# Softplus operands straight from PSUM, earlier spill of B and C, a longer loop body and a changed layer order in a fused vision and scan kernel

## What was changed

It has four parts. In the scan stage ScalarE now reads each convolution and each delta product twice from PSUM, once with Relu and once with Abs, where it read it once with Identity, took Abs of the copy later, and GpSimd took the maximum with zero. The product that gives B and C goes to bank 5 and to step 3, its copy to step 3 and its spill to step 5 (they were in steps 8, 9 and 10), and `xz2`, which shares the bank, goes from step 3 to step 5; `k_yn` goes from step 15 to step 0 of the next round. The loop holds 14 units in place of two. In the layer stage `p_res` comes behind the scores that follow it, `t_sq` ahead of the `norm` that it followed, and the query and key products swap banks, so that only the second of them has to wait for `t_done`.

```diff
@@ -369,10 +369,6 @@
                     yield "values", 0, i - 1, 0
                 if i == 0 and tail:
                     yield "values", -1, 3, 0
-                if i == 0 and prep:
-                    yield "p_res", 1, 0, 0
-                if i == 0 and fold:
-                    yield "fold", 0, 0, 0
                 if i == 1 and tail:
                     yield "t_proj", -1, 0, 0
                 if i == 2 and tail:
@@ -381,17 +377,21 @@
                     yield "p_sq", 2, 0, 0
                 if i < 2 and cur:
                     yield "scores", 0, i + 2, 0
+                if i == 0 and prep:
+                    yield "p_res", 1, 0, 0
+                if i == 0 and fold:
+                    yield "fold", 0, 0, 0
                 if cur:
                     yield "keys", 0, i, 1
                     yield "mrow", 0, i + 1, 0
+                if i == 1 and tail:
+                    yield "t_sq", -1, 0, 0
                 if i > 0 and cur:
                     yield "norm", 0, i - 1, 0
                 if i == 0 and tail:
                     yield "norm", -1, 3, 0
                 if i == 1 and prep:
                     yield "p_v", 1, 0, 0
-                if i == 1 and tail:
-                    yield "t_sq", -1, 0, 0
                 if i == 2 and prep:
                     yield "scores", 1, 0, 0
                 if i == 2 and tail:
@@ -573,10 +573,10 @@
                         done(pe, "p_squared", u)
                         pe.matmul(ps[:, 6, 0:T2], mean[:, :], sqp, start=True, stop=True).then_inc(sems["p_vared"], 1)
                     elif name == "p_qk":
+                        done(pe, "p_normed", u)
+                        pe.matmul(ps[:, 6, 0:T2], wq_f, y, start=True, stop=True)
                         done(pe, "t_done", shift(u, -3))
-                        done(pe, "p_normed", u)
-                        pe.matmul(ps[:, 5, 0:T2], wq_f, y, start=True, stop=True)
-                        pe.matmul(ps[:, 6, 0:T2], wk_f, y, start=True, stop=True).then_inc(sems["p_qk_mm"], 1)
+                        pe.matmul(ps[:, 5, 0:T2], wk_f, y, start=True, stop=True).then_inc(sems["p_qk_mm"], 1)
                     elif name == "p_v":
                         done(pe, "p_qk_out", u)
                         for b in range(2):
...
@@ -949,31 +949,32 @@
 
         NORMS = ("load", "n_sq", "n_var", "n_rs", "n_norm", "txt", "n_txt", "n_bias", "k_center", "k_sq", "k_var",
                  "k_rs", "k_norm", "k_res", "k_rs2", "k_yn")
-        CONV = ("xz0", "cv0", "xz1", "cv1", "su_abs", "su_relu", "su_exp", "su_ln", "su_err", "su_cor")
-        INNER = ("su3", "dt", "cvd", "xz2", "z_tanh", "z_half", "z_gate", "sd_abs", "sd_relu", "sd_exp", "sd_ln",
-                 "sd_err", "sd_cor", "sd3", "du", "dbc", "dbc_cp", "spill")
+        CONV = ("xz0", "cv0", "xz1", "cv1", "su_exp", "su_ln", "su_err", "su_cor")
+        INNER = ("su3", "dt", "cvd", "dbc", "dbc_cp", "spill", "xz2", "z_tanh", "z_half", "z_gate", "sd_exp",
+                 "sd_ln", "sd_err", "sd_cor", "sd3", "du")
         POST = ("gate", "f_center", "f_sq", "f_var", "f_rs", "f_norm", "f_1", "f_gelu", "f_2", "f_add", "f_T", "f_cp", "store")
-        BETWEEN = (("gate", "su3"),
+        BETWEEN = (("k_yn", "gate", "su3"),
                    ("k_res", "f_center", "dt", "n_sq"),
                    ("load", "cvd", "f_sq"),
-                   ("f_var", "xz2", "sd_abs", "f_rs"),
-                   ("n_var", "sd_exp", "sd_relu", "n_rs", "f_norm"),
-                   ("f_1", "sd_ln", "n_norm"),
+                   ("dbc", "f_var", "f_rs", "dbc_cp"),
+                   ("n_var", "sd_exp", "n_rs", "f_norm"),
+                   ("spill", "xz2", "f_1", "sd_ln", "n_norm"),
                    ("txt", "f_gelu", "z_tanh", "tables", "sd_err"),
                    ("z_half", "sd_cor", "sd3", "f_2", "n_txt", "n_bias"),
-                   ("dbc", "f_add", "z_gate", "du"),
-                   ("f_T", "xz0", "dbc_cp"),
-                   ("spill", "xz1", "f_cp", "cv0"),
+                   ("f_add", "z_gate", "du"),
+                   ("f_T", "xz0"),
+                   ("xz1", "f_cp", "cv0"),
                    ("k_center", "store", "cv1"),
-                   ("su_abs", "k_sq"),
-                   ("k_var", "su_exp", "su_relu"),
+                   ("k_sq",),
+                   ("k_var", "su_exp"),
                    ("su_ln", "k_rs", "su_err"),
-                   ("su_cor", "k_rs2", "k_norm", "k_yn"))
+                   ("su_cor", "k_rs2", "k_norm"))
         OFFSET = {**{c: 3 for c in NORMS}, **{c: 2 for c in CONV}, **{c: 1 for c in INNER}, **{c: -1 for c in POST}}
-        OFFSET["k_res"] = 2
+        OFFSET["k_res"] = OFFSET["k_yn"] = 2
         assert TAPS == 4 and NS == len(BETWEEN)
         assert sorted(NORMS + CONV + INNER + POST + ("tables",)) == sorted(c for cs in BETWEEN for c in cs)
         AHEAD, SPREAD = 2, 3
+        LAP = 7 if (PAIRS - 2) % 7 == 0 else 1
         SOFT = {"su": 0, "sd": 1}
 
         def real(u, d):
@@ -1006,15 +1007,17 @@
             run(first, ((c, 1, 0) for c in NORMS))
             run(first, ((c, 0, 0) for c in INNER))
             run(first, ((c, 1, 0) for c in CONV))
-            run(first, ((c, 2, 0) for c in NORMS if c != "k_res"))
+            run(first, ((c, 2, 0) for c in NORMS if OFFSET[c] == 3))
             run(first, (("spread", 0, n) for n in range(SPREAD)))
             run(first, (("ahead", 0, n) for n in range(AHEAD)))
             run(first, (("decay", 0, 0),))
             run(first, ticks3(norms=True, conv=True, inner=True, post=False))
-            with eng.Fori(0, PAIRS - 2) as it:
+            with eng.Fori(0, (PAIRS - 2) // LAP) as it:
                 at_block()
-                run((it, 1, it), ticks3(norms=True, conv=True, inner=True, post=True))
-                run((it + 1, 0, it + 1), ticks3(norms=True, conv=True, inner=True, post=True))
+                for j in range(LAP):
+                    q = it * LAP + j
+                    run((q, 1, q), ticks3(norms=True, conv=True, inner=True, post=True))
+                    run((q + 1, 0, q + 1), ticks3(norms=True, conv=True, inner=True, post=True))
             at_block()
             run(shift(last, -2), ticks3(norms=False, conv=True, inner=True, post=True))
             run(shift(last, -1), ticks3(norms=False, conv=False, inner=True, post=True))
...
@@ -1125,10 +1128,6 @@
                         passed(pool)
                         pool.tensor_tensor(images(hu(u), NT), images(hc)[:, :, 0:NT], images(skip)[:, :, 0:NT], ALU.add)
                         pool.tensor_tensor(tu(u), images(hc)[:, :, NT:S], images(skip)[:, :, NT:S], ALU.add).then_inc(sems["k_res"], 1)
-                    elif name in ("su_relu", "sd_relu"):
-                        done(pool, "sp_abs", u, SOFT[name[:2]])
-                        passed(pool)
-                        pool.tensor_scalar(flat(cv), flat(cv), 0.0, 0.0, ALU.max, ALU.add).then_inc(sems["sp_relu"], 1)
                     elif name == "z_half":
                         done(pool, "z_tanh", u)
                         passed(pool)
@@ -1144,7 +1143,6 @@
                         else:
                             done(pool, "m_decay", shift(u, -2), 2 * NS - 1)
                             dst = delta[:, par]
-                        done(pool, "sp_relu", u, SOFT[name[:2]])
                         done(pool, "sp_cor", u, SOFT[name[:2]])
                         passed(pool)
                         pool.tensor_tensor(flat(dst), flat(cv), lg, ALU.add).then_inc(sems[name[:2] + "_out"], 1)
@@ -1230,7 +1228,7 @@
                             pe.matmul(ps[:, bank, 0:S2], wck[:, k], rows_, start=(k == 0), stop=False)
                         pe.matmul(images(ps[:, bank, 0:S2])[:, :, 0:TAPS - 1], ident[:, :], edge, start=False, stop=True).then_inc(sems["xz_mm"], 1)
                     elif name == "xz2":
-                        done(pe, "dt_out", u, 1)
+                        done(pe, "dbc_out", u)
                         pe.matmul(ps[:, 5, 0:S2], wp_f[:, D:2 * D], yn[:, par, :, PADW:PADW + S], start=True, stop=True).then_inc(sems["z_mm"], 1)
                     elif name == "dt":
                         done(pe, "su_out", u)
@@ -1239,12 +1237,9 @@
                         for k in range(2):
                             pe.matmul(ps[:, 5 + 2 * k, 0:S2], wdt_f, uu[:, par, k, :], start=True, stop=True).then_inc(sems["dt_mm"], 1)
                     elif name == "dbc":
-                        done(pe, "f_rstd", shift(u, -2))
-                        before = 1 if isinstance(u[0], int) and u[0] + u[1] == 0 else 2
-                        if real(u, before):
-                            done(pe, "n_txt_out", shift(u, before))
+                        done(pe, "dt_out", u, 1)
                         for k in range(2):
-                            last = pe.matmul(ps[2 * NS * k:2 * NS * k + 2 * NS, 7, 0:S2], wx[:, RANK:RANK + 2 * NS], uu[:, par, k, :],
```

(32 more changed lines are left out.)

## The program it belongs to

```python
# layer, four times (softmax over 8 heads of 16 features)
y = layernorm(h, ln1_w[i], ln1_b[i])
q, k, v = split_heads(y @ qkv_w[i] + qkv_b[i])
attn = softmax(einsum('bhnd,bhmd->bhnm', q, k) * scale)
h = h + (merge(einsum('bhnm,bhmd->bhnd', attn, v)) @ proj_w[i] + proj_b[i])
y = layernorm(h, ln2_w[i], ln2_b[i])
h = h + (gelu(y @ fc1_w[i] + fc1_b[i]) @ fc2_w[i] + fc2_b[i])
# scan, on x = layernorm(concat(layernorm(h), txt))
xin, z = split(layernorm(x) * ln_g + ln_b) @ W_proj
def direction(u):                       # called on xin and on xin reversed
    u = softplus(causal_dwconv(u, conv_w, conv_b))
    dt, B, C = split(u @ W_x, [32, 48])
    delta = softplus(dt @ W_dt + b_dt)
    # 16 states: h = exp(delta * A) * h + delta * B * u ;  y = sum over states of h * C
    return y + u * D
x = (x1 + x2) * silu(z) + skip
# then h + W2 gelu(W1 layernorm(h) + b1) + b2, W1 and W2 lower triangular
```

## Where the time went without the edit

| | us |
|---|---|
| median of 3 runs (lowest to highest) | 5839.01 (5836.77 to 5849.36) |
| profiled execution, its own time | 5842.21 |
| its span in the profile | 5840.5 |
| TensorE busy in the span | 4903.8 (84%) |
| VectorE busy | 4265.0 (73%) |
| ScalarE busy | 3707.7 (63%) |
| GpSimd busy | 2021.3 (35%) |

### Its profile

The page is one execution under the profiler, slowest core; times in us unless marked ns, Lnnn a source line. Parts: engine busy times, 40 slices in busy tenths (PEclk is TensorE's granted clock), DMA queues, the critical chain, the costliest instruction groups (busy, mean ns, idle before and its releaser), DMA issues. The chain is left out here.

```text
span 5840.5 us, 107411 instructions
## 1 busy us (share of the span) xinstructions
PE 4903.8 (84%) x29773; PEld 2783.7 (48%) x29773; DVE 4265.0 (73%) x9915; ACT 3707.7 (63%) x6767; POOL 2021.3 (35%) x1113
## 2 busy tenths in 40 slices
PE   7979888988988888998888889588777777877776
PEld 2235555555555555555555555233333333333332
DVE  2027777767777777777777777298888888888897
ACT  4536666656666656666666666476666666666664
POOL 0001111001111010111011100288888788878885
PEclk9989999999999999999999999689989989988998
DMA  9963333323333233333233333176666666666665
GB/s 108 111 69 55 50 48 45 48 48 49 50 50 50 42 48 49 49 50 50 43 50 47 48 47 49 35 253 236 244 239 241 238 244 239 243 242 236 240 248 203
DMA packets 355893, 691.29 MB, mean 118 GB/s; under 512 B 44407, under 2 KB 290080, under 8 KB 355712
## 3 DMA queue, kind: packets, MB, share of 16 engines
q1 hardware_dynamic: 355712, 689.37, 50.4%
HBM read 523.03 MB, written 11.26 MB: 91 GB/s over the span
## 5 line engine op out<-in xcount | busy, mean ns | idle before, releaser
L731 ACT ACTIVATE arena<-ps 128x394 f32<-128x394 f32 (+1 forms) x2048 | 904.8, 494 | 852.1 <-PE ps L646 850.6
L1494 DVE TENSOR_TENSOR_SCAN ps<-ps,arena 128x458 f32<-128x458 f32 x1024 | 1082.0, 1102 | 202.6 <-POOL arena L1162 129.0
L1162 POOL TENSOR_TENSOR arena<-arena 128x916 f32<-128x916 f32 x512 | 1102.3, 2167 | 362.4 <-DMA arena<-rows_bc 326.6
L836 DVE TENSOR_REDUCE arena<-ps 128x2 f32<-128x394 f32 (+1 forms) x2048 | 1056.6, 556 | 113.0 <-PE ps L625 113.0
L521 POOL TENSOR_SCALAR arena<-arena 128x788 bf16<-128x788 f32 x128 | 108.4, 847 | 2902.6 <-DVE arena L811 2902.6
L1416 ACT ACTIVATE ps<-arena 128x456 f32<-128x456 f32 x1024 | 649.1, 643 | 592.1 <-DVE ps L1494 584.6
L644 PE MATMUL ps<-arena 96*128 96x197 bf16 (+1 forms) x4096 | 808.0, 252 | 7.0 <-issue 5.9
L1291 PE MATMUL ps<-arena,ident 128*128 128x458 f32 x1024 | 547.6, 619 | 307.4 <-DVE arena L1502 303.3
L646 PE MATMUL ps<-arena 128*128 128x197 bf16 (+1 forms) x4096 | 804.4, 251 | 0.0
L625 PE MATMUL ps<-arena 96*128 96x197 bf16 (+1 forms) x4096 | 559.4, 255 | 146.4 <-DVE arena L836 122.7
L1502 DVE TENSOR_TENSOR arena<-ps,arena 128x458 f32<-128x458 f32 x1024 | 590.5, 618 | 0.0
(11 more groups left out here) (229 smaller groups left out, 7992.4 us busy)
## 6 DMA issues: line engine op xcount, KB each, us to landing
arena<-rows_bc SPq DMA_DIRECT2D x512, 916.0 KB, 4.5
arena<-arena SPq DMA_DIRECT2D x1536, 98.5 KB, 4.1
arena<-in_x SPq DMA_DIRECT2D x192, 196.0 KB, 19.0
out<-arena SPq DMA_DIRECT2D x32, 128.0 KB
rows_bc<-arena SPq DMA_DIRECT2D x64, 57.2 KB
out<-arena SPq DMA_DIRECT2D x32, 101.0 KB
arena<-in_txt SPq DMA_DIRECT2D x32, 32.0 KB, 4.0
arena<-in_L_tok_qkv_w SPq DMA_DIRECT2D x4, 192.0 KB
```

What stands on the lines that cost most here:

```text
L731: sc.activation(probs[0:KT[t], ap, t, 2 * j:2 * j + 2].rearrange("p b n -> p (b n)"), ps[0:KT[t], 2 + j, 0:2 * NT], ACT.Exp).then_inc(sems ...
L836: dve.tensor_reduce(negmax[0:KT[t], ap, t, 2 * j:2 * j + 2], ps[0:KT[t], j, 0:2 * NT].rearrange("p (b n) -> p b n", b=2), AX.X, ALU.max, n ...
L1162: pool.tensor_tensor(flat(inp[:, n % DEEP]), flat(du[:, par]), bcrep[:, n % RING, 0], ALU.mult).then_inc(sems["m_inp"], 1)
L1494: dve.tensor_tensor_scan(ps[:, 2 + k, 0:S2], ps[:, k, 0:S2], inp[:, n % DEEP, k], 0.0, ALU.mult, ALU.add).then_inc(sems["m_scan"], 1)
```

## A guess before measuring

VectorE was taken to set the scan stage's pace, with TensorE's waits the layer stage's gain; 45 + 25 + 70 + 55 = 195 us, less 20 for unlisted waits, gave 5,664 us, range 5,550 to 5,780.

## On the chip

Run time went down by 2.7%.

The kernel after takes 5,686.84 us (median of 4 runs, 5,681.82 to 5,692.30) against 5,839.57 us; the ratio is 0.9734 (95% interval 0.9722 to 0.9745), 153 us faster. Its profiled execution took 5,681.82 us, with a span of 5,680.1 us against 5,840.5 us.

What follows compares the result with a forecast made beforehand.

Steps and rivals of the forecast that it cites:

- The longer loop: Scan stage: 14 loop passes become 2, so 12 VectorE waits of about 3.8 us with nothing released go, 45 us.
- `k_yn` in the next step: Scan stage: VectorE's 0.8 us wait for `k_norm` in every unit goes, some 25 us over 30 units.
- VectorE's waits for GpSimd's inputs: Scan stage: lost maxima and earlier spill remove somewhat over half of about 125 us of waits, 70 us.
- four short extra reads against two long ones: Scan stage, ScalarE: the exchange of reads hardly changes its load; no time counted.
- The layer stage: TensorE's waits for `t_done` and a maximum, some 230 us: a quarter, 55 us, gained by first product and later `p_res`.
- The rival: Layer stage: later `p_res` delays next unit's queries and keys, about 1.1 us in 126 rounds, 140 us; slower: chance 0.08.

## Afterwards

### Why the prediction was right, and which of its steps were not

The forecast was 5,664 us, 175 us faster; measured were 5,687 us, 153 us faster. The sum came near, but three of its four terms had another cause or size than was said.

The main cause of the outcome: of the 160 us between the two profiled executions 100 lie in the scan stage and 67 in the layer stage (the stretches around them grew by 7). In the scan stage, from the first scan to the last, VectorE's idle time fell from 249 to 121 us, while it was busy 28 us longer. Two parts of the change were found to earn time there: the softplus operands that ScalarE makes from PSUM, which free GpSimd of its maxima, and `k_yn` in the next round. With the first put back the traced stretch of the scans was 44 to 64 us longer, but in the slowest of five executions; an estimate over 32 executions, from the time and the granted clock of each, gives 27 us for it and 22 us for `k_yn` at equal clock. Undone one at a time the parts do not add up to the 100 us, and how the rest is shared between them isn't shown. In the layer stage two changes of order, ScalarE's square `t_sq` ahead of the norm and the swap of the PSUM banks of the query and key products (only the second of them then waits for `t_done`), shorten a median round from 24.80 to 23.68 us; in the profiled execution TensorE's clock then gave about half of that back.

- The longer loop was counted at 45 us, as 12 waits of VectorE of 3.8 us with nothing released: wrong. These gaps at the loop's end (49.0 us in 13 waits) are gone, but with the loop of two put back the kernel took 5,668.5 us, not more than the kernel after, and at equal clock 4 us more, with an error of 7. The step that failed was to count each gap in full as time gained: with the loop of two put back 14 gaps returned, of 22.9 us in all, and the stretch of the scans was no longer than without them. Why they cost nothing isn't shown.
- `k_yn` in the next step was counted at 25 us, its wait of 0.8 us in each unit: right. Put back, the wait returned and the stretch of the scans was 10 to 30 us longer (22 us at equal clock).
- VectorE's waits for GpSimd's inputs were counted at 70 us, somewhat over half of their 125, by the lost maxima and by the earlier spill of B and C, which was to clear the queue of one load. The waits fell by more (129 to 30 us in the stage), but the time that was gained is less. The lost maxima are worth 44 to 64 us by one trace and 27 us at equal clock. The earlier spill costs time: with the product, its copy and the spill back in their late steps the waits for GpSimd rise to 117 us, and yet the kernel is the fastest of all, 5,626.8 us, 27 us below the kernel after at equal clock. With the earlier spill VectorE's waits for ScalarE went from 37 to 112 us, and its correction of the softplus, an operation of 916 columns, meets GpSimd's products and takes 1,819 ns in the mean, where it takes 1,120 with the late spill. So some 40 us came back as busy time of VectorE.
- That four short extra reads against two long ones hardly change ScalarE's load is right for the load (3,708 and 3,700 us busy), but the order changed. Behind its wait for the delta product ScalarE has four reads to do where it had two before it can give the next decay. First the kernel before, then the kernel after (timeline of ScalarE):

```profile
4691.08 1.35 ACT L1367 ACTIVATE arena<-ps,arena 128x458 f32<-128x458 f32 x2 [1.62 <-PE ps L1240]
4692.33 0.55 ACT L1339 ACTIVATE arena<-ps 128x458 f32<-128x458 f32 x1
4692.76 1.21 ACT L1416 ACTIVATE ps<-arena 128x456 f32<-128x456 f32 x2
```

```profile
4706.72 0.64 ACT L1363 ACTIVATE arena<-ps,arena 128x458 f32<-128x458 f32 x1 [2.87 <-PE ps L1238]
4707.26 0.64 ACT L1364 ACTIVATE arena<-ps,arena 128x458 f32<-128x458 f32 x1
4707.79 0.64 ACT L1363 ACTIVATE arena<-ps,arena 128x458 f32<-128x458 f32 x1
4708.31 0.65 ACT L1364 ACTIVATE arena<-ps,arena 128x458 f32<-128x458 f32 x1
4708.84 0.57 ACT L1334 ACTIVATE arena<-ps 128x458 f32<-128x458 f32 x1
4709.27 1.24 ACT L1410 ACTIVATE ps<-arena 128x456 f32<-128x456 f32 x2
```

  From the first read to the decays it is 1.7 us before and 2.6 us after, and VectorE stands still for 2.65 us at that point of the unit (the next scan, at 4,709.97 us). Its waits for the decay rose from 24 to 64 us over the stage. ScalarE's wait for the delta product itself is longer too, 2.87 us against 1.62; how VectorE's wait divides between the two isn't shown.
- The layer stage was counted at 55 us, a quarter of two waits of TensorE, by the swap of banks and the later `p_res`: 67 us, but not from these two alone. The swap of banks is worth 0.46 us a round. The later `p_res`, which was to free the scores, is worth nothing: put back, the round stays at 23.68 us, since the wait only stood at the keys instead. The square ahead of the norm, which the sum left out, is worth 0.65 us a round. Together that is 141 us over 126 rounds (1.12 x 126). But the stage's time at 1.2 GHz rose from 173 to 317 us, which costs half of the difference, 72 us: 141 - 72 = 69 us, and 67 were measured. That 67 us lie near the 55 is in part luck: another execution of the same kernel had 201 us at 1.2 GHz and a stage 56 us shorter. That the clock falls more with the shorter round is no accident of one trace, though: seven executions with a round of 23.68 us had 201 to 328 us at 1.2 GHz in the stage, four with a round of 24.14 us or more 109 to 173 us.
- The rival, that the later `p_res` delays the next unit's queries and keys, did not come about: TensorE's waits for their copies are 9 us in 5 waits in the whole kernel, as before (8 us in 3).

What stays open: why the parts of the scan stage do not add up (the softplus operands alone, on the kernel before, bring 13 us; no two parts were put back together), and why the clock falls more often in the shorter round.

### What to carry to other kernels

Where TensorE bounds a stage, read the granted clock of that stage beside the waits: an idle time taken away can come back as time at the half clock, and "time less half of the time at the half clock" compares two kernels where the times themselves scatter. A wait that vanishes from the list is not a gain until the next one in line is known: the later `p_res` and the earlier spill both took away the wait that they were aimed at, and neither made the kernel faster. Look also at the mean duration of the instructions: with the earlier spill one of VectorE's became longer by some 40 us in all while its waits fell. And a profiled execution is one of several: before a part is priced by its trace, see where that execution stands among the others.

### What the runs showed of the hardware

TensorE's clock fell behind short waits. In a round with a fall, TensorE had waited 0.98 us for the row of maxima; the matmuls that follow then take 1.54 and 2.57 us where they take 0.88 and 1.59 us in the round before (timeline of the kernel after):

```profile
2399.85 0.88 PE L654 MATMUL ps<-arena 128*32 128x197 f32 x16
2400.66 1.59 PE L594 MATMUL ps<-arena 128*128 128x394 f32 x4
...
2422.72 0.26 PE L644 MATMUL ps<-arena 96*128 96x197 bf16 x1 [0.98 <-DVE arena L851]
2423.53 1.54 PE L654 MATMUL ps<-arena 128*32 128x197 f32 x16
2424.99 2.57 PE L594 MATMUL ps<-arena 128*128 128x394 f32 x4
```

In 36 of the 59 falls in the layer stage of the kernel after this wait is the last gap of TensorE, of those over 0.25 us, before the fall. The kernels in which TensorE waits for longer in each round had fewer falls: 29 with the square put back behind the norm (one more wait, of 0.44 us), 17 with the banks put back (a wait of 0.85 us in place of one of 0.33), against 37 to 60 with the shorter round. The Trainium skill (TensorE: Matmul & The Clock Gate, What's actually happening) says that the gate follows how busy the array has been and knows two levels; the second agrees with the records here, and the first does not say why a kernel with more idle time would fall less often.

GpSimd can hold up VectorE. With `p_res` later, the cast L841 of 8 columns meets GpSimd's subtraction L524 and takes 1.43 us in one of each round's four, not 0.17 us (0.48 us there in the kernel before); it ends as L524 ends (2,022.03 and 2,022.01 us). VectorE first, then GpSimd, in the kernel after:

```profile
2020.60 1.43 DVE L841 CAST arena<-arena 128x8 bf16<-128x8 f32 x1
2022.07 0.17 DVE L843 TENSOR_TENSOR arena<-arena 128x8 f32<-128x8 f32 x1
```

```profile
2019.29 0.85 POOL L521 TENSOR_SCALAR arena<-arena 128x788 bf16<-128x788 f32 x1 [20.68 <-DVE arena L811]
2020.32 1.69 POOL L524 TENSOR_TENSOR arena<-arena 128x788 bf16<-128x788 f32 x1 [0.18 <-POOL arena L521]
```

The Trainium skill (SBUF — State Buffer, SBUF: two separate sides) says that the two engines share a pair of ports under an exclusive lock, held for a whole instruction, and that the loser is fully blocked; of VectorE's operations it names those in a two-port mode and those with two inputs in SBUF. The trace agrees, by the 1.26 us; whether the cast ran in such a mode no run here shows. In the scan stage the same shows in the 916-column operation of the correction, which has two inputs in SBUF, 1,151 ns before and 1,750 ns after in the mean, so that part of VectorE's busy time after is a hidden wait.
